# A 320-byte unused buffer ahead of the gather slots of a deformable-convolution and mixture-of-experts kernel

## The chip, the cores and the metric

The kernel runs on one core of a Trainium2 chip. The metric is the device time of one execution in microseconds; of several executions the median is given. An execution that was taken by the hardware profiler gives the rows below.

## The reference

One "metaformer" layer on an image tensor x of shape 2 x 256 x 96 x 96 (18,432 pixels of 256 channels), all in fp32:

```python
x = x + deform_conv_bn_relu(ln_c(x), w_off, b_off, w_dcn, b_dcn, gamma, beta)
t = to_tokens(x)
t = t + moe(ln_t(t), router_w, w1, b1, w2, b2)      # 8 experts, top 2, out = tokens + sum of gated expert outputs
x = from_tokens(t)
```

The part that matters here is the deformable convolution. A 3x3 convolution gives every pixel, for each of nine taps, an offset (dy, dx) and a mask. At the shifted place the normalised image is sampled bilinearly from its four neighbours:

```python
val = gather(y0, x0) * (wy0 * wx0) + gather(y0, x0 + 1) * (wy0 * wx1) \
    + gather(y0 + 1, x0) * (wy1 * wx0) + gather(y0 + 1, x0 + 1) * (wy1 * wx1)
sampled = val * mask
out = einsum('bckhw,ock->bohw', sampled, w_dcn)
```

So 18,432 x 9 samples are gathered, each of four corners of 256 channels. Batch normalisation over all pixels, a ReLU and the residual follow, and then the layer of experts.

## The kernel before

The kernel works in five stages, one after the other, on one core.

1. The image is normalised and written to a table in HBM, `patch_table`, whose rows of 2,048 bytes hold a pixel and the one below it (256 channels each). The offsets are computed on the way, and from them VectorE makes `index` and `weight`.
2. The gather stage. Pixels go in tiles of 128, one per partition. For each of 144 tiles and nine taps, GpSimd issues one indirect DMA: 128 descriptors, each of which reads two neighbouring rows of the table (four corners, 4,096 bytes) and writes them to one partition of a slot of the buffer `patch`. That is 1,296 gathers of 524,288 bytes. ScalarE multiplies the first corner by its weight into PSUM (L615), VectorE adds the other three (L850, the last of them into `blend`), TensorE transposes the result (L1236), ScalarE copies it to `samp` (L622), and TensorE multiplies it by the weights of the tap (L1249). Of the results, the first 12 groups of 512 pixels go through `cres` to HBM (SyncE's queue), the others stay in `base`.
3. Batch normalisation, residual, router, and a scatter of the tokens to the experts' rows (GpSimd).
4. 80 blocks of 512 rows go through the experts.
5. The last stage fetches the two expert rows of every token from HBM into `ygot`, adds them up, transposes them, and stores `out_y` from the buffer `res`.

The order around the gathers is set by ten slots and by semaphores. These lines issue them:

```python
for n in range(SAMPLES):
    ...
    if n >= SLOTS:
        pool.wait_ge(slot_free, n - SLOTS + 1)
    pool.indirect_dma_start(
        patch[:, n % SLOTS, :], None, table[0:ENTRIES],
        bass.IndirectOffsetOnAxis(ap=index[:, tile, k:k + 1], axis=0),
    ).then_inc(gathered[n % SLOTS], 16)
```

ScalarE waits on `gathered` for its slot, and VectorE's last addition for a sample raises `slot_free`. So up to ten gathers are under way or in use.

Buffers lie in SBUF in the order in which they are entered, a scope over the one that was closed before it. `base` starts at byte 20,032 of each partition and is 147,456 bytes long, `gates` follows with 1,152, and then comes the scope `s2` of the gather stage: `patch` (10 slots of 4,096 bytes) at byte 168,640, `blend` at 209,600, `samp` at 213,696 and `cres` at 217,792. Each of these four starts 192 bytes past a multiple of 512, and so does each slot. When `s2` is closed, the buffers of the later stages are laid over it from byte 168,640 on. `ygot` starts at byte 169,792 and `res` at 202,560, which are 64 bytes past a multiple of 256.

Of the kernel before, what the change touches and what calls it, by code (L numbers as in the profile page):

```python
# [16 lines left out]
F32 = mybir.dt.float32  # L17
# [7 lines left out]
P = 128  # L25
# [61 lines left out]
def build_metaformer(nc, x, w_off, b_off, w_dcn, b_dcn, gamma, beta, router, experts,  # L87
# [13 lines left out]
    with ExitStack() as ctx:  # L101
        def sb(name, shape, dt=F32, scope=ctx):
            return scope.enter_context(nc.sbuf_tensor(name, shape, dt))
# [73 lines left out]


        s2 = ExitStack()
        patch = sb("patch", [P, SLOTS, PATCH], F32, s2)  # L180
        blend = sb("blend", [P, 2, ST, C], F32, s2)
        samp = sb("samp", [P, 2, HALVES, SP_PIX], F32, s2)
# [1280 lines left out]
```

## Time and profile before

| | |
|---|---|
| time, median of 3 runs | 3387.34 us (3386.28 to 3392.96) |
| the profiled execution's own time | 3391.53 us |
| its span, first to last instruction | 3389.6 us |
| gather stage: first gather issued, last addition begun | 401.7 us, 2120.0 us |
| busy in the span: TensorE, VectorE, ScalarE, GpSimd | 84%, 76%, 48%, 54% |

Busy shares are those of an average over five unlike stages. "DMA share" is the busy time of the core's 16 DMA engines over 16 times the stretch; a little over 1 is possible, since packets on one engine overlap at their ends. A wait is put down to what ended it.

### The profile page before, as it was taken

To read this page: it belongs to the slowest core of one execution; us is meant where nothing else is said; L and a number is where in the kernel's file an instruction comes from. 1 tells how busy PE (TensorE), PEld (TensorE's weight loads), DVE (VectorE), ACT (ScalarE), POOL (GpSimd) and SP (SyncE) were. 2 spreads that over 40 slices of the span, in tenths; PEclk is the share of its full clock that TensorE was granted. 3 is DMA by queue.
4 is the path that set the end of the run, shared out by engine and by line. 5 is a ranking of instruction groups with operands and counts; after the bars stand their busy time and mean duration, and the time that the engine had idled before them with its cause. 6 is when DMAs were issued, how large, how long until landed. Compare 5 with 4: busy or idle time off the path is not lost.

```text
span 3389.6 us, 52298 instructions
## 1 busy us (share of the span) xinstructions
PE 2843.2 (84%) x14193; PEld 2134.8 (63%) x14193; DVE 2566.2 (76%) x8017; ACT 1612.8 (48%) x3249; POOL 1815.2 (54%) x1908
## 2 busy tenths in 40 slices
PE   1999699999999999999999999655553999999954
PEld 1666376666666667666667676333333888888844
DVE  2666799999999999999999999677773444444456
ACT  0444355555555555555555555565551232222234
POOL 0000177676767777777777776177775444444410
PEclk6999899999999999999999999677776999999978
DMA  5566399999999999999999999444434767777789
GB/s 161 177 180 179 130 389 410 408 405 406 404 404 405 402 403 405 403 403 404 404 404 404 403 402 384 148 148 134 144 117 136 218 215 211 217 212 215 216 315 386
DMA packets 333036, 1009.47 MB, mean 298 GB/s; under 512 B 44492, under 2 KB 66764, under 8 KB 332716
## 3 DMA queue, kind: packets, MB, share of 16 engines
q0 software_dynamic: 215808, 759.59, 56.9%
q1 hardware_dynamic: 117036, 247.65, 23.7%
q8 instruction: 81, 1.33, 0.2%
q14 instruction: 111, 0.91, 0.1%
HBM read 859.65 MB, written 147.42 MB: 297 GB/s over the span
## 4 chain that ended last, share of the span: by engine, by line
DMA 35%; PE 25%; DVE 16%; ACT 9%; issue 7%; POOL 6%; SPq 2%; ACTq 0%; POOLq 0%; DVEq 0%
DMA patch<-patch_table,index 28%; PE banks L1363 8%; DVE banks L850 7%; PE banks L1353 6%; PE banks L1195 6%; DVE blend L850 4%; POOL patch L516 4%; DMA out_y<-res 3%; POOL patch_table L527 3%; DMA patch_table<-tok,to_row 2%; ACT banks L615 2%; PE banks L1344 2%; ACT tok L686 1%; ACT hid L725 1%; PE banks L1284 1%
## 5 line engine op out<-in xcount | busy, mean ns | idle before, releaser
L516 POOL DMA_INDIRECT patch<-patch_table,index x1296 | 1215.2, 938 | 894.3 <-DVE bnmv L864 401.3
L1249 PE MATMUL banks<-samp,wdcn 128*128 128x256 f32 x5184 | 1227.0, 380 | 0.0
L850 DVE SCALAR_TENSOR_TENSOR banks<-patch,weight,banks 128x256 f32<-128x256 f32 x2592 | 1118.4, 483 | 82.0 <-ACT banks L615 40.7
L1249 PEld LDWEIGHTS banks<-samp,wdcn 128*128 128x128 f32 x5184 | 935.5, 190 | 100.6
L615 ACT ACTIVATE banks<-patch,weight 128x256 f32<-128x256 f32 x1296 | 619.1, 478 | 713.6 <-DMA patch<-patch_table,index 517.6
L1236 PE MATMUL banks<-ident,blend 128*128 128x128 f32 x2592 | 479.2, 294 | 139.6 <-DVE blend L850 107.3
L850 DVE SCALAR_TENSOR_TENSOR blend<-patch,weight,banks 128x256 f32<-128x256 f32 x1296 | 561.0, 474 | 0.0
L1236 PEld LDWEIGHTS banks<-ident,blend 128*128 128x128 f32 x2592 | 262.8, 141 | 448.0 <-issue 337.8
L544 POOL DMA_INDIRECT results<-yrow,dest_i x320 | 306.8, 959 | 346.7 <-DVE yrow L1100 269.8
L527 POOL DMA_INDIRECT patch_table<-tok,to_row x288 | 293.0, 1017 | 185.5 <-DVE to_row L1038 104.2
L622 ACT ACTIVATE samp<-banks 128x512 f32<-128x512 f32 x648 | 374.5, 578 | 12.6 <-PE banks L1249 12.0
L1363 PE MATMUL banks<-wexp,hid 128*128 128x256 f32 x1280 | 306.9, 382 | 4.8
L1353 PE MATMUL banks<-xT,wexp 128*128 128x256 f32 x1280 | 292.2, 382 | 2.1 <-DMA wexp<-in_experts 2.1
L1353 PEld LDWEIGHTS banks<-xT,wexp 128*128 128x128 f32 x1280 | 245.0, 191 | 36.5 <-issue 2.5
L1363 PEld LDWEIGHTS banks<-wexp,hid 128*128 128x128 f32 x1280 | 230.4, 190 | 39.6 <-ACT hid L725 14.1
L725 ACT ACTIVATE hid<-banks,wexp 128x256 f32<-128x256 f32 x320 | 129.8, 472 | 246.6 <-PE banks L1353 246.1
L1100 DVE TENSOR_TENSOR yrow<-banks,wexp 128x512 f32<-128x512 f32 x160 | 110.6, 691 | 167.1 <-PE banks L1363 162.4
L1195 PE MATMUL banks<-xpad,woff 128*96 (+1 forms) x576 | 203.5, 503 | 15.1 <-ACT zsh L571 15.1
L1093 DVE COPY xT<-banks 128x512 f32<-128x512 f32 x160 | 109.6, 685 | 138.4 <-PE banks L1344 138.4
L725 ACT ACT_TABLE_LOAD x40 | 51.3, 1283 | 264.4 <-PE banks L1353 264.4
L1195 PEld LDWEIGHTS banks<-xpad,woff 128*96 128x96 f32 x576 | 91.1, 165 | 107.7 <-issue 107.7
L771 DVE BATCH_NORM_STATS2 lnst<-banks 96x6 f32<-96x256 f32 x192 | 68.2, 414 | 112.4 <-PE banks L1175 112.4
(164 smaller groups left out, 2331.5 us busy)
## 6 DMA issues: line engine op xcount, KB each, us to landing
wexp<-in_experts SPq DMA_DIRECT2D x80, 641.0 KB, 4.2
xrow<-patch_table SPq DMA_DIRECT2D x160, 258.0 KB, 2.8
ygot<-results SPq DMA_DIRECT2D x72, 512.0 KB, 7.2
patch_table<-xn SPq DMA_DIRECT2D x48, 576.0 KB, 3.4
patch<-patch_table,index POOLq DMA_INDIRECT x1296, 9.0
xin<-in_x SPq DMA_DIRECT2D x48, 384.0 KB, 3.8
xx<-in_x SPq DMA_DIRECT2D x36, 512.0 KB, 5.0
out_y<-res SPq DMA_DIRECT2D x36, 512.0 KB, 6.4
```

The costliest lines, as they stand in the source:

```text
L516: pool.indirect_dma_start(patch[:, n % SLOTS, :], None, table[0:ENTRIES], bass.IndirectOffsetOnAxis(ap=index[:, tile, k:k + 1], axis=0),). ...
L527: pool.indirect_dma_start(rows, bass.IndirectOffsetOnAxis(ap=to_row[:, q, a * MT + t:a * MT + t + 1], axis=0), tok[:, q, t, :], None).then ...
L544: pool.indirect_dma_start(results, bass.IndirectOffsetOnAxis(ap=dest_i[:, s, u, j:j + 1], axis=0), yrow[:, u, j], None).then_inc(y_out[u], 16)
L615: nc.scalar.activation(acc_ps[n % ACCS], patch[:, n % SLOTS, 0:C], ACT.Copy, scale=weight[:, tile, k, 0:1]).then_inc(prod_done, 1)
L622: nc.scalar.activation(samp[:, t % 2], st_ps[t % 2], ACT.Copy).then_inc(samp_ready, 1)
L725: last = nc.scalar.activation(hid[:, u, m], h_ps[u][:, m], ACT.Gelu, bias=b1s[:, s, m:m + 1])
L850: ins = nc.vector.scalar_tensor_tensor(blend[:, t % 2, j] if c == CORNERS - 1 else acc, patch[:, n % SLOTS, c * C:(c + 1) * C], weight[:, ...
L1195: last = nc.tensor.matmul(z_ps, woff[:, h, dy].rearrange("p b j -> p (b j)"), xpad[:, h, bass.ds((row + dy) * WP, ROWS * WP)], start=(dy = ...
L1236: last = nc.tensor.transpose(st_ps[t % 2][:, h, j * P:(j + 1) * P], blend[:, t % 2, j, h * P:(h + 1) * P], ident[:])
L1249: last = nc.tensor.matmul(cv_ps[g % 2][:, m], wdcn[:, h, k, m * P:(m + 1) * P], samp[:, t % 2, h], start=(k == 0 and h == 0 and m == 0), s ...
L1353: last = nc.tensor.matmul(h_ps[u][:, m], w1s[:, s, h, m * P:(m + 1) * P], xT[:, u, h], start=(h == 0), stop=(h == HALVES - 1))
L1363: last = nc.tensor.matmul(y_ps[u][:, j], hid[:, u, h, j * P:(j + 1) * P], w2s[:, s, h], start=(h == 0), stop=(h == HALVES - 1))
```

## The change

One buffer is entered at the head of the scope `s2`, and nothing uses it:

```diff
         s2 = ExitStack()
+        sb("pad_to_512", [P, 80], F32, s2)
         patch = sb("patch", [P, SLOTS, PATCH], F32, s2)
         blend = sb("blend", [P, 2, ST, C], F32, s2)
         samp = sb("samp", [P, 2, HALVES, SP_PIX], F32, s2)
         cres = sb("cres", [P, 2, HALVES, 2 * SP_PIX], F32, s2)
         s2.close()
```

80 fp32 numbers are 320 bytes in each partition. `patch` then starts at byte 168,960, which is 330 x 512, `blend` at 209,920, `samp` at 214,016 and `cres` at 218,112, all multiples of 512; a slot is eight times 512 bytes, so every slot begins at one. The four buffers end 320 bytes later than before. Every other buffer keeps its address, in SBUF and in HBM. The instructions of each engine, their order and their waits are the same, one for one; the lines of the code below the new one are numbered one higher.

## Rows read from the trace of the kernel before

**Rows 1.** The page: busy time of each engine; then DMA by fortieths of the span.
```profile
PE 2843.2 (84%) x14193; PEld 2134.8 (63%) x14193; DVE 2566.2 (76%) x8017; ACT 1612.8 (48%) x3249; POOL 1815.2 (54%) x1908
...
DMA  5566399999999999999999999444434767777789
```

**Rows 2.** Stretches of the gather stage: length, busy us by engine, TensorE's clock, DMA share, GB/s.
```profile
core 0: us, PE busy (x) PEld busy (x) DVE busy (x) ACT busy (x) POOL busy (x), PEclk, DMA share, GB/s
440.00:460.00 20.00, 19.25 (x102) 15.50 (x100) 19.77 (x51) 12.28 (x27) 14.99 (x16) 1.00 1.03 409
...
500.00:600.00 100.00, 92.70 (x455) 68.40 (x454) 94.38 (x236) 58.09 (x122) 70.55 (x77) 1.00 1.03 410
1000.00:1500.00 500.00, 468.69 (x2300) 347.63 (x2300) 477.87 (x1192) 295.87 (x620) 358.68 (x384) 1.00 1.02 404
1500.00:2000.00 500.00, 469.09 (x2308) 348.44 (x2306) 479.19 (x1199) 295.01 (x618) 359.89 (x385) 1.00 1.02 404
```

**Rows 3.** Who waited for whom, 1000 to 2000 us: us in total, times, longest.
```profile
ACT banks L615 <- DMA patch<-patch_table,index: 315.4, 611, 1.5
...
POOL patch L516 <- DVE blend L850: 154.6, 362, 1.3
...
DVE banks L850 <- ACT banks L615: 19.4, 39, 0.8
```

**Rows 4.** The chain that ended last, 1000 to 2000 us, by line.
```profile
by line: DMA patch<-patch_table,index 56.9%; DVE banks L850 14.1%; DVE blend L850 8.7%; POOL patch L516 8.1%; issue 7.0%; ACT banks L615 4.0%; DVE stats L858 1.4%
```

**Rows 5.** DMA, 1000 to 2000 us: GB/s by fortieths; a queue's packets, MB, share; landing time.
```profile
GB/s 406 405 402 406 404 402 406 402 403 399 400 406 403 408 400 408 401 408 392 409 406 404 403 405 406 398 405 405 407 401 408 389 409 407 406 405 403 402 402 407
...
q0 software_dynamic: 110455, 402.20, 101.6%
...
patch<-patch_table,index POOLq DMA_INDIRECT x768, 9.0
```

**Rows 6.** The same for 440 to 460 us: the gathers' queue and their landing time.
```profile
q0 software_dynamic: 2240, 8.16, 102.2%
...
patch<-patch_table,index POOLq DMA_INDIRECT x16, 7.9
```

**Rows 7.** The tile patch: instructions with duration in ns (min/median/max), first and last start.
```profile
L850 DVE SCALAR_TENSOR_TENSOR banks<-patch,weight,banks x2592: 469/483/491, 421.7 to 2119.2; 128x256 f32<-128x256 f32 x200
L516 POOL DMA_INDIRECT patch<-patch_table,index x1296: 932/937/1313, 401.7 to 2108.9; - x186
L615 ACT ACTIVATE banks<-patch,weight x1296: 458/478/489, 406.2 to 2117.9; 128x256 f32<-128x256 f32 x186
L850 DVE SCALAR_TENSOR_TENSOR blend<-patch,weight,banks x1296: 468/474/478, 423.3 to 2120.0; 128x256 f32<-128x256 f32 x186
```

**Rows 8.** Stretches of the last stage, columns as in rows 2.
```profile
3320.00:3330.00 10.00, 6.05 (x27) 5.34 (x28) 6.33 (x15) 5.44 (x9) 0.00 (x0) 0.50 1.04 415
3330.00:3340.00 10.00, 6.62 (x35) 5.64 (x34) 7.46 (x18) 4.65 (x8) 0.00 (x0) 0.67 1.03 415
3340.00:3350.00 10.00, 4.29 (x36) 3.88 (x36) 6.09 (x15) 4.42 (x8) 0.00 (x0) 1.00 1.04 416
3350.00:3360.00 10.00, 4.76 (x26) 3.81 (x24) 6.87 (x17) 5.45 (x9) 0.00 (x0) 0.68 1.03 414
3360.00:3370.00 10.00, 7.09 (x36) 6.14 (x36) 6.93 (x17) 4.16 (x7) 0.00 (x0) 0.64 1.03 416
```

**Rows 9.** DMA of the last stage, 3340 to 3380 us: its queue, and what it moved.
```profile
q1 hardware_dynamic: 5905, 16.36, 102.0%
...
ygot<-results SPq DMA_DIRECT2D x18, 512.0 KB, 6.8
out_y<-res SPq DMA_DIRECT2D x11, 512.0 KB, 6.4
```

**Rows 10.** The tile ygot: VectorE's instructions of the same kind, columns as in rows 7.
```profile
L1152 DVE SCALAR_TENSOR_TENSOR ygot<-ygot,gates,base x144: 475/479/488, 3248.2 to 3380.6; 128x256 f32<-128x256 f32 x144
L1157 DVE SCALAR_TENSOR_TENSOR ygot<-ygot,gates x72: 476/482/486, 3249.9 to 3381.6; 128x256 f32<-128x256 f32 x72
```

## The prediction

> **What bounds the kernel now.** I read the page first. Its busy shares name TensorE, but they are a mean over five stages, and the line of DMA shares below them shows a block of 20 fortieths at 9 or more [rows 1]. That block is the gather stage, and it is the only stage in which the buffers of the change exist. So I cut this stage into stretches. From 1000 to 2000 us nothing changes from one half to the next: DMA share 1.02, 404 GB/s, VectorE busy for 957.06 of 1000 us (477.87 + 479.19), TensorE's clock at its full level [rows 2]. DMA and VectorE both look full, and what decides between them is who waits for whom. ScalarE, which reads a gathered slot first, stands 315.4 us waiting for the gather's data. VectorE stands only 19.4 us waiting for ScalarE, and GpSimd 154.6 us for VectorE to give a slot back [rows 3]. The chain agrees: 56.9% of this stretch is the DMA of the gathers, against 14.1% and 8.7% for the two forms of VectorE's L850 [rows 4].
>
> It remains to ask whether the DMA is short of rate or of requests. A gather lands 9.0 us after its issue [rows 5], while a gather is finished every 1.30 us (below). So about seven gathers stand in the queue at any moment, and the 16 engines are never without work. The gather stage is bound by the rate at which the DMA engines move data, with VectorE about 4% behind.
>
> **The numbers that price a change here.** In 1000 us the gathers' queue moved 402.20 MB [rows 5]. A gather is 524,288 bytes, so one takes 524.288 / 402.20 = 1.3036 us. There are 1,296 of them [rows 7], so 0.01 us on each is 13 us on the kernel. Nothing outside the stage overlaps with it, so what is won or lost here appears in full at the end.
>
> The floor under a faster gather is VectorE. It spent 957.06 us on the 768 samples of this stretch [rows 2, 5], 1.2462 us for each, batch statistics included. Only 1.3036 - 1.2462 = 0.0574 us can be won before VectorE becomes the bound, 0.0574 x 1,296 = 74 us in all.
>
> **The change part by part.** It adds no instruction, removes none and moves none past another; no queue gets a new entry and no wait is added. So there is no issue time to add up. What it does is to shift the destination of the gathers, and the operands of the engines that read `patch`, `blend`, `samp` and `cres`, by 320 bytes.
>
> The readers first. VectorE's additions from `patch` take 483 and 474 ns [rows 7]. The same operation of the same size on `ygot`, which lies at another offset (64 past a multiple of 256, not 192), takes 479 and 482 ns [rows 10]. One set reads PSUM too, the other SBUF alone, and the four medians lie within 9 ns, so I see no price of an offset. I cost the readers at nothing. What covers this is the slack between 1.2462 and 1.3036: three additions of a sample would each have to grow by 0.0574 / 3 = 19 ns before VectorE sets the pace, and each ns beyond that would cost 3 x 1,296 = 3.9 us. ScalarE, at 295 of 500 us, has far more room [rows 2].
>
> Then the writes, where the bound is. The trace of before holds no gather into a slot that begins at a multiple of 512, so I bound its price from both sides.
>
> The most favourable row is the last stage. There the DMA share is also 1.02 to 1.04, so the engines are full, and they move 414 to 416 GB/s, 415.2 as a mean of five stretches [rows 8]. If the whole gap to the gathers were due to their offset, an aligned gather would take 524.288 / 415.2 = 1.2627 us: 0.0409 x 1,296 = 53 us less. But this row argues against that reading. `ygot` and `res`, which those transfers write and read, begin 64 bytes past a multiple of 256, so they are no better placed than the slots are, and still they run 3% faster. By engine time it is the same: 640 engine-us x 1.020 / 16.36 MB = 39.9 engine-us per MB there [rows 9], 16,000 x 1.016 / 402.20 = 40.4 in the gathers [rows 5]. An offset as such does not hold a transfer at 404 GB/s. What else differs is that the gathers read scattered rows and that their descriptors come from GpSimd's software queue, and the change touches neither.
>
> A second row is the gather stage itself, early. From 440 to 460 us the queue moved 8.16 MB in 20 us, 408.0 GB/s or 1.2850 us for a gather, with the DMA share at 1.03 [rows 2, 6]. The slots lay where they lie later. So the same offset allows 408, and the 1.4% lost afterwards is something else. If alignment took that something away, it would be worth 0.0186 x 1,296 = 24 us.
>
> The unfavourable bound is the slowest fortieth of the steady stretch, 389 GB/s [rows 5]: 524.288 / 389 = 1.3478 us, or +57 us over the stage.
>
> Between these ends I take the row that is nearest, transfers into and out of offset buffers that are no slower than the gathers, and put the effect at 0. The sum is 3391.5 us for the profiled execution as for one after; the median of the runs lies 4.2 us under that execution's own time, and I forecast on it: 3387.3 us.
>
> A rule of the Trainium skill speaks against this. "DMA: Bandwidth & Descriptors", in "How a descriptor splits into AXI transactions", says that a transaction must start at a multiple of 256 bytes, so that a descriptor which starts elsewhere begins with a transaction whose leading bytes are moved for nothing. By my estimate from that page, 4,096 bytes at 192 past a multiple need 134 beats of 32 bytes in place of 128, 4.7% more, which would bring the gather from 1.3036 to about 1.245 us, just at VectorE's floor. The page words it for reads, and here the offset is on the write side, in SBUF. The rows of the last stage, whose offset of 64 should cost extra beats too, do not show it.
>
> **The rivals.** *The offset is part of the gathers' price* (faster). For it: they run at 404 GB/s where full engines elsewhere reach 415. Against it: the last stage's offset, and the early 408. It gives between 3387.3 - 24 = 3363 us, when only the late loss goes, and 3387.3 - 53 = 3334 us, when the gathers reach the last stage's rate.
>
> *The offset costs more than that, and VectorE becomes the bound.* An aligned write would then be 4.4% or more cheaper and ScalarE would wait for no data; the stage stops at VectorE's 1.2462 us, 3387.3 - 74 = 3313 us. For it speaks only that the DMA engines, at 1.02, turn any shorter packet into time at once [rows 5]; against it speak the same rows as above. This is where the skill's rule on 256 bytes would lead.
>
> *Alignment makes the writes slower.* With every slot at a multiple of 512, all 16 engines begin and end their packets at the same place within 512 bytes, where VectorE and ScalarE begin their reads too. If they got in each other's way in SBUF, the gather rate would fall, and since the DMA is the bound it would tell at once: below 400.6 GB/s (1.3036 + 0.0052 us) the kernel is slower by 0.2%. At 389 GB/s it would take 3387.3 + 57 = 3445 us. For it: in the steady stretch, with VectorE at 96%, the rate is 1.4% under that of 440 to 460 us. Against it: VectorE was at 19.77 of 20 us then as well [rows 2], and all slots already shared one offset.
>
> "SBUF — State Buffer" of the Trainium skill says in its opening section that engine ports and DMA ports are separate and cannot contend; by that rule the last rival has no mechanism. No row here isolates it.
>
> *The change doesn't do what it says*: not a real case, since the addresses follow from the sizes of the buffers ahead.
>
> **How the numbers follow.** About 0.2%, 6.8 us, is what a measurement of this kernel can tell from no change. No change within that: 0.67. Faster by the near part of the first rival, 7 to 30 us: 0.15. Its far part, towards 53 us: 0.05. VectorE's floor: 0.05. Slower: 0.08. So faster 0.25, same 0.67, slower 0.08. The range takes in the likeliest case and the near part of the first rival, and leaves out the far part, VectorE's floor and the slow rival, 0.18 together: from 3355 us (24 us off, and the run-to-run scatter below that) to 3397 us (the highest run shown, 3393, and half as much scatter again).
>
> **What the profile after would show.** If I am right: from 1000 to 2000 us the gathers' queue again at 402 MB give or take 2, DMA share 1.02, landing 9.0 us, ScalarE waiting some 315 us for data, VectorE at 957 us, L850 at 483 and 474 ns. If the first rival is right: 408 to 415 MB in such a stretch, VectorE at 970 to 990, ScalarE's wait for data shorter and its wait for VectorE longer. If VectorE's floor is reached: VectorE near 1000 of 1000 us, DMA share under 1, landing time well under 9.0 us, since the queue runs empty. If the slow rival is right: under 400 MB, or L850 longer by tens of ns. I would be wrong above all if writes at an offset cost something only for scattered 4,096-byte packets of the software queue, which the last stage's rows cannot exclude.

## The result, and the profile after

The changed kernel takes 3353.8 us (median of 4 runs, 3345.6 to 3357.0) against 3387.9 us before (median of 4): a ratio of 0.9893, interval 0.9873 to 0.9914. It is 34 us faster. I had forecast no change, with a range that began at 3355 us.

The profiled execution after has a span of 3355.2 us. The gathers' DMA from 1000 to 2000 us, with the columns of [rows 5]:

```profile
q0 software_dynamic: 113287, 412.51, 101.9%
...
patch<-patch_table,index POOLq DMA_INDIRECT x786, 8.4
```

The same engines, as full as before (101.9% against 101.6%), move 412.51 MB instead of 402.20. A gather takes 524.288 / 412.51 = 1.2710 us instead of 1.3036. A gather sends one packet of 4,096 bytes to each of 128 partitions. So the gain shows best as the mean time that one of 16 full engines gives to a packet: 16 x 4,096 / 402.20 = 162.9 ns before and 16 x 4,096 / 412.51 = 158.9 ns after. That is 4.1 ns for each packet, eight packets per gather and engine, 1,296 gathers: 42 us if the whole stage ran at the steady rates.

The 4.1 ns are a mean, and no fixed addition to every packet. The traces have each packet's own duration (ends overlap a little, so it is longer than the mean time above). From 1000 to 2000 us, 99% of the 4,096-byte packets take 159 ns or less after. Before, 41% take no longer than that, and 58% take 160 to 172 ns.

Stretches of the stage, columns as in [rows 2]:

```profile
440.00:460.00 20.00, 19.47 (x103) 15.54 (x101) 20.00 (x53) 12.43 (x27) 15.12 (x17) 1.00 1.03 419
500.00:600.00 100.00, 94.28 (x463) 69.36 (x462) 96.52 (x242) 59.08 (x124) 72.08 (x78) 1.00 1.03 419
1000.00:1500.00 500.00, 476.37 (x2360) 356.04 (x2359) 486.41 (x1223) 303.72 (x634) 368.12 (x393) 1.00 1.02 414
1500.00:2000.00 500.00, 476.41 (x2360) 355.97 (x2360) 487.40 (x1224) 302.65 (x634) 368.63 (x394) 1.00 1.02 413
```

The gain is there from the start of the stage. The first stretch moves 419 GB/s where it moved 409, so the early rate that I had taken for a rate without a price [rows 2, 6] carried the price too. VectorE is busy for 973.8 of 1000 us, against 957.1.

The instructions that touch `patch`, columns as in [rows 7]:

```profile
L851 DVE SCALAR_TENSOR_TENSOR banks<-patch,weight,banks x2592: 465/481/492, 421.5 to 2080.2; 128x256 f32<-128x256 f32 x200
L517 POOL DMA_INDIRECT patch<-patch_table,index x1296: 932/938/1309, 401.5 to 2070.1; - x186
...
L851 DVE SCALAR_TENSOR_TENSOR blend<-patch,weight,banks x1296: 465/473/479, 423.1 to 2081.0; 128x256 f32<-128x256 f32 x186
```

The instructions themselves are as long as before, within 2 ns. From the first gather's issue to the start of the last addition the stage took 2081.0 - 401.5 = 1679.5 us, against 1718.3. That is 38.8 us less, of which 34.4 arrive in the span: the rest of the profiled execution is 4 to 5 us longer after than before. The router's scatter accounts for it here:

```profile
L528 POOL DMA_INDIRECT patch_table<-tok,to_row x288: 956/961/1893, 2149.6 to 2553.1; - x144
```

Its first and last issue lie 403.5 us apart, before 399.0 (2188.3 to 2587.3). In the profiles of the runs below this distance is anywhere from 398 to 405 us, with offsets of both kinds at both ends, so I read nothing into it.

The waits, 1000 to 2000 us, in the order of [rows 3]:

```profile
ACT banks L616 <- DMA patch<-patch_table,index: 384.5, 730, 1.8
...
POOL patch L517 <- DVE blend L851: 122.1, 329, 1.2
...
DVE banks L851 <- ACT banks L616: 18.5, 31, 1.1
```

ScalarE's wait for the gather grew, although gathers land sooner (8.4 us, before 9.0). Beside that wait, ScalarE stood 93.1 us for VectorE's `blend` before and 8.8 us now; a wait is put down to what ended it last, and that is now more often the data. GpSimd's wait for a free slot fell from 154.6 to 122.1 us. The sum of one engine's waits for one thing does not measure who holds the stage back; the MB of a full queue do.

### The profile page after: what moved, and what is told of

Read it like the earlier page. It is cut to its first block, busy times and chain, and to the rows that moved or that the text cites. A ratio compares the mean times of both kernels' runs of the same rounds, so it can differ in the third digit from the quotient of the medians.

```text
span 3355.2 us, 52298 instructions
## 1 busy us (share of the span) xinstructions
PE 2831.9 (84%) x14193; PEld 2130.9 (64%) x14193; DVE 2558.2 (76%) x8017; ACT 1614.1 (48%) x3249; POOL 1822.7 (54%) x1908
## 4 chain that ended last, share of the span: by engine, by line
DMA 29%; PE 25%; DVE 21%; POOL 8%; issue 8%; ACT 7%; SPq 2%; ACTq 0%; POOLq 0%; DVEq 0%
DMA patch<-patch_table,index 22%; DVE banks L851 11%; PE banks L1364 9%; PE banks L1354 6%; DVE blend L851 6%; PE banks L1196 6%; POOL patch_table L528 4%; POOL patch L517 4%; DMA out_y<-res 3%; DMA patch_table<-tok,to_row 2%; PE banks L1345 2%; ACT banks L616 1%; ACT hid L726 1%; ACT tok L687 1%; ACT zsh L572 1%
## 5 line engine op out<-in xcount | busy, mean ns | idle before, releaser
L851 DVE SCALAR_TENSOR_TENSOR banks<-patch,weight,banks 128x256 f32<-128x256 f32 x2592 | 1111.5, 482 | 50.3 <-ACT banks L616 36.4
L851 DVE SCALAR_TENSOR_TENSOR blend<-patch,weight,banks 128x256 f32<-128x256 f32 x1296 | 560.5, 473 | 0.0
```

What stands on the lines that cost most here:

```text
L851: ins = nc.vector.scalar_tensor_tensor(blend[:, t % 2, j] if c == CORNERS - 1 else acc, patch[:, n % SLOTS, c * C:(c + 1) * C], weight[:, ...
```

## The experiments

All times are compared with the kernel before on the same chip. Behind each ratio stands its 95% interval; the ratio comes from all executions of both kernels and can differ a little from the quotient of the two medians. The runs ask in turn which buffer counts, which offset, whether the engines take part, and why the last stage misled me.

**Which buffer.** In the first run the slots alone get the new offset; a second unused buffer keeps the other three 192 bytes past a multiple of 512. In the second run all but the slots get it.

```diff
+        sb("pad_a", [P, 80], F32, s2)
         patch = sb("patch", [P, SLOTS, PATCH], F32, s2)
+        sb("pad_b", [P, 48], F32, s2)
```

> Only the gather slots move to a multiple of 512 (patch); blend, samp and cres keep their old place, 192 bytes past one. Theory 1 (the start of the DMA's destination sets the price): like the changed kernel, about 34 us faster than before, the gathers' queue at 412 to 413 MB in the stretch from 1000 to 2000 us. Theory 2 (the place of what the engines read and write sets it): like before, 402 MB, within 7 us of 3388.

Measured: 3356.2 us, ratio 0.9899 (0.9882 to 0.9915). Its gathers, 1000 to 2000 us:

```profile
q0 software_dynamic: 113205, 412.22, 101.9%
```

```diff
         patch = sb("patch", [P, SLOTS, PATCH], F32, s2)
+        sb("pad_b", [P, 80], F32, s2)
```

> The gather slots stay 192 bytes past a multiple of 512; blend, samp and cres move to multiples of 512. Theory 1: like before, 402 MB in the stretch, within 7 us of 3388. Theory 2: 15 to 34 us faster.

Measured: 3391.8 us against 3390.7, ratio 0.9998 (0.9988 to 1.0007).

```profile
q0 software_dynamic: 110404, 402.02, 101.6%
```

The whole gain is in the place of the gather slots. Where `blend`, `samp` and `cres` lie makes no difference that shows (at most 0.12%, by the interval), so theory 2 falls.

**Which offset.** The unused buffer gets 64, 128, 192 or 32 bytes in place of 320 (`[P, 16]`, `[P, 32]`, `[P, 48]`, `[P, 8]`).

> All four buffers 256 bytes past a multiple of 512, so at a multiple of 256. If the price goes by multiples of 256 bytes: as fast as the changed kernel, 412 MB, about 3354 us. If only a multiple of 512 helps: 402 to 407 MB, 3371 to 3388 us.

Measured: 3356.4 us, ratio 0.9901 (0.9884 to 0.9917).

```profile
q0 software_dynamic: 113210, 412.23, 101.9%
```

> All four buffers 64 bytes past a multiple of 256, which is where the last stage's buffer ygot lies. If every start off a multiple of 256 costs the same: like before, 402 MB, within 7 us of 3388. If the place of ygot is harmless, as my prediction took it to be from the last stage's rate: near the changed kernel, 410 MB or more, about 3360 us or less.

Measured: 3390.1 us against 3390.7, ratio 1.0002 (0.9992 to 1.0011).

```profile
q0 software_dynamic: 110444, 402.17, 101.5%
```

> All four buffers 128 bytes past a multiple of 256. If only a multiple of 256 is free (theory 1 as it stands): like before, 402 MB in the stretch from 1000 to 2000 us, within 7 us of 3390. If a multiple of 128 is enough: 412 MB, about 3355 us.

Measured: 3388.3 us against 3391.7, ratio 0.9990 (0.9981 to 1.0000).

```profile
q0 software_dynamic: 110526, 402.47, 101.7%
```

> All four buffers 224 bytes past a multiple of 256, so at a multiple of 32 but not of 64. If any start off a multiple of 256 costs the same, as 64 and 192 did: 402 MB, within 7 us of 3390. If the price goes by how many pieces the odd ends make, or by 64-byte lines: under 400 MB, slower than 3397 us.

Measured: 3397.4 us against 3391.7, ratio 1.0013 (1.0004 to 1.0023).

```profile
q0 software_dynamic: 110314, 401.69, 101.6%
```

A multiple of 256 bytes is what counts; 256 does as well as 512. Off it, 64, 128 and 192 cost the same. The kernel whose buffers start 224 past, off a multiple of 64, was 0.13% slower than before, and neither reading of that expectation is met in full. In its profile the gather stage is 2.3 us longer than before (402.3 to 2122.9 us), and the scatter's issues lie 403.1 us apart, within the spread named above. So some 2 us at most are shown to be the gathers' own.

**Do the engines take part?** VectorE adds only the fourth corner, once for an offset of 192 and once with the slots at a multiple of 512. The second and third corners are left out of the result.

```diff
-                    for c in range(1, CORNERS):
+                    for c in range(CORNERS - 1, CORNERS):
...
-                            if c == 1:
+                            if c == CORNERS - 1:
```

> Slots 192 past a multiple of 512 as before, and VectorE adds only the fourth corner, so two of its three additions for a sample are left out. If the price of the offset lies in the DMA engines and their path alone: still 402 MB and landing near 10 us or more, since more slots wait in the queue. If it comes from VectorE reading SBUF at the same time: 408 to 413 MB.

Measured (one execution): 3374.9 us. Gathers from 1000 to 2000 us, then an early stretch and the first half of that one, with VectorE's busy time as the third that is given:

```profile
q0 software_dynamic: 111378, 405.57, 102.0%
...
patch<-patch_table,index POOLq DMA_INDIRECT x773, 11.5
```

```profile
500.00:600.00 100.00, 90.49 (x457) 69.42 (x456) 39.06 (x85) 58.32 (x122) 71.75 (x77) 1.00 1.03 410
1000.00:1500.00 500.00, 459.23 (x2311) 352.16 (x2309) 199.07 (x428) 296.14 (x620) 361.12 (x386) 1.00 1.03 408
```

> The same with slots at a multiple of 512. If the changed kernel is held by the DMA alone: 412 to 414 MB as with all three additions. If VectorE, at 974 of 1000 us, holds it back by now and then: 416 to 420 MB.

Measured (one execution): 3339.2 us.

```profile
q0 software_dynamic: 114333, 416.31, 102.2%
...
patch<-patch_table,index POOLq DMA_INDIRECT x793, 10.8
```

```profile
500.00:600.00 100.00, 92.26 (x467) 71.06 (x466) 40.13 (x86) 59.56 (x126) 74.31 (x80) 1.00 1.03 419
1000.00:1500.00 500.00, 472.04 (x2378) 362.67 (x2377) 204.88 (x440) 304.63 (x639) 369.96 (x396) 1.00 1.02 417
```

With VectorE at 199 and 205 of 500 us the two still stand 405.57 to 416.31 MB apart: 161.6 and 157.4 ns a packet, 4.2 ns, as with all three additions (4.1). So the price does not come from VectorE's additions.

Both rates are nearly 1% above those with all additions. The first expectation had not foreseen that (405.57 MB lies between its two readings); the second had it as VectorE holding the stage back. But VectorE's load alone does not do it. From 500 to 600 us the rates are the same with one addition as with three, 410 and 410 GB/s with the slots 192 past, 419 and 419 with aligned ones, with VectorE at 40% or at some 95%. What parts them later is a few long packets. From 440 to 600 us, 0.1 to 0.2% of the 4,096-byte packets take over 200 ns in all four kernels. From 1000 to 2000 us it is 0.9% before and 0.6% after the change, 0.4% and 0.3% with one addition, and such a packet takes some 430 ns. With all additions they are the larger part of what the rate loses in the course of the stage, at either offset. What makes them long is not shown: with one addition VectorE does less, but slots also come free sooner and more gathers are under way (they land after 11.5 and 10.8 us instead of 9.0 and 8.4).

**Why was the last stage no witness?** Ahead of it, 160 extra loads of 512 KB go from `results` into `ygot` from SyncE's queue and then, once those are over, 160 more from GpSimd's. No engine computes meanwhile; GpSimd's busy time below is the issuing. The runs with such bursts were executed once each.

```diff
+                def burst(q, done):
+                    for n in range(BURST):
+                        if n >= FETCHES:
+                            q.wait_ge(done[n % FETCHES], 16 * TOP * (n // FETCHES))
+                        for a in range(TOP):
+                            q.dma_start(ygot[:, n % FETCHES, a * MT:(a + 1) * MT], ...).then_inc(done[n % FETCHES], 16)
...
+                burst(sp, sp_burst)
...
+                burst(pool, pool_burst)
```

> The kernel of before, with 160 extra loads of 512 KB ahead of the last stage, no store beside them: the same results rows into ygot, first from SyncE's queue, then as many from GpSimd's software queue, four of ygot's slots in turn, all starting 64 past a multiple of 256. They add some 200 us for each queue. If the price of an offset comes out wherever all 16 engines only write SBUF: both bursts at 401 to 406 GB/s. If only the software queue pays it: SyncE's burst at 412 or more, GpSimd's at 401 to 406. If it needs scattered reads: both at 412 or more.

Stretches of SyncE's burst and of GpSimd's, with `ygot` 64 past a multiple of 256:

```profile
3310.00:3400.00 90.00, 0.00 (x0) 0.00 (x0) 0.00 (x0) 0.00 (x0) 0.00 (x0) 0.50 1.03 410
3500.00:3600.00 100.00, 0.00 (x0) 0.00 (x0) 0.00 (x0) 0.00 (x0) 39.43 (x76) 0.50 1.03 410
```

> The same with ygot and res at multiples of 512: both bursts at 412 to 420 GB/s under every one of these readings. The difference to the run at 64 is the price of the offset for each queue.

The same with 192 unused bytes ahead of `ygot`, which puts it at a multiple of 512:

```profile
3310.00:3400.00 90.00, 0.00 (x0) 0.00 (x0) 0.00 (x0) 0.00 (x0) 0.00 (x0) 0.50 1.03 420
3500.00:3600.00 100.00, 0.00 (x0) 0.00 (x0) 0.00 (x0) 0.00 (x0) 41.89 (x81) 0.50 1.03 420
```

410 against 420 GB/s, on either queue: 159.8 and 156.0 ns a packet, 3.8 ns. Plain loads of contiguous rows into the very buffer that I took for a free one pay as the gathers do. (I had put the rate at 64 lower, at 401 to 406 GB/s; the bursts are faster than the gathers' steady rate at both offsets.) The price needs neither scattered reads nor the software queue.

And yet moving `ygot` and `res` in the changed kernel shows no gain:

```diff
         sb("pad_to_512", [P, 80], F32, s2)
...
+        sb("pad_y", [P, 48], F32, sf)
         ygot = sb("ygot", [P, FETCHES, TOP * MT, C], F32, sf)
```

> The changed kernel with 192 unused bytes ahead of ygot too, so that ygot and res of the last stage begin at multiples of 512. If the last stage pays for its offset as the gathers did, 2.5% of its 140 us: 3 to 4 us below the changed kernel. If loads mixed with stores do not pay: the same as the changed kernel, within 2 us.

Measured: 3357.1 us, ratio 0.9890 (0.9871 to 0.9909). A stretch of its last stage:

```profile
3280.00:3300.00 20.00, 10.04 (x64) 8.72 (x63) 13.92 (x34) 9.13 (x16) 0.00 (x0) 0.79 1.04 416
```

> The changed kernel itself, on the same chip as the run with ygot and res moved as well: ratio to before 0.987 to 0.991.

Measured: 3357.2 us, ratio 0.9894 (0.9878 to 0.9911). The same stretch:

```profile
3280.00:3300.00 20.00, 11.62 (x60) 9.93 (x60) 13.65 (x32) 10.19 (x18) 0.00 (x0) 0.66 1.04 416
```

The times alone could not show the 3 to 4 us in question, as either interval is wider than that. The rates are equal, 416 GB/s, and the packets say the same. In the kernel before, from 3340 to 3376 us, those of 4,096 bytes take 159.1 ns on average and those of 2,048 take 84.3; with `ygot` and `res` aligned, from 3290 to 3340 us, it is 159.0 and 84.1. So the last stage pays next to nothing for its offset.

The last stage loads and stores at once, so two more runs take its kinds of transfer apart, on SyncE's queue with eight under way and nothing else running: 96 stores of 4,096 bytes a partition, 192 loads of 2,048 bytes a partition, then 64 loads and 64 stores of 4,096 in turn.

```diff
+                burst("store", [store_of(n, n % FETCHES) for n in range(96)])
+                burst("short", [(ygot[:, n % 4, n // 4 % 4 * 2:n // 4 % 4 * 2 + 2], rows_of(n, 2)) for n in range(192)])
+                burst("mixed", [load_of(n // 2) if n % 2 == 0 else store_of(n // 2, 2 + n // 2 % 2) for n in range(128)])
```

> The kernel of before with three bursts on SyncE's queue ahead of the last stage, ygot 64 past a multiple of 256: stores only (4,096 bytes of ygot from each partition to HBM), short loads only (2,048 bytes to each partition), and loads and stores of 4,096 bytes in turn. If only writes into SBUF pay for the offset: stores as fast as at a multiple of 512. If each load packet pays once, whatever its length: the short loads lose twice the share that long ones lost, 4 to 5%. If a load pays by the byte: 2.4%, as the long ones. Loads and stores in turn: no loss, as the last stage's moved buffers suggest; a loss of 1 to 1.2% if loads pay there too and that run could not show it.

Stretches of the stores, the short loads, and the two in turn, at the offset of 64:

```profile
3300.00:3360.00 60.00, 0.00 (x0) 0.00 (x0) 0.00 (x0) 0.00 (x0) 0.00 (x0) 0.50 1.02 406
3410.00:3490.00 80.00, 0.00 (x0) 0.00 (x0) 0.00 (x0) 0.00 (x0) 0.00 (x0) 0.50 1.05 387
3550.00:3650.00 100.00, 0.00 (x0) 0.00 (x0) 0.00 (x0) 0.00 (x0) 0.00 (x0) 0.50 1.03 420
```

> The same with ygot at a multiple of 512: the rates to compare with; short loads near 400 GB/s, long stores near 420, loads and stores in turn near 416 to 420.

At a multiple of 512:

```profile
3300.00:3360.00 60.00, 0.00 (x0) 0.00 (x0) 0.00 (x0) 0.00 (x0) 0.00 (x0) 0.50 1.03 420
3410.00:3490.00 80.00, 0.00 (x0) 0.00 (x0) 0.00 (x0) 0.00 (x0) 0.00 (x0) 0.50 1.05 406
3550.00:3650.00 100.00, 0.00 (x0) 0.00 (x0) 0.00 (x0) 0.00 (x0) 0.00 (x0) 0.50 1.03 420
```

Stores alone pay too, 406 against 420 GB/s (161.4 and 156.0 ns a packet, 5.4 ns), against the reading that only writes into SBUF do. Short loads lose 387 against 406, 4.7%: 84.7 and 80.7 ns, again 4.0 ns. So the mean price goes by the packet and not by the byte. And loads and stores in turn lose nothing: 420 at either offset. That settles why the last stage ran free: it loads and stores at once.

## Why the prediction was wrong, point by point

**The bound** was right: the gather stage is held by the DMA engines' rate. Shorter packets became time at once, and the DMA share stayed at 1.02. So was the lever, 13 us of the kernel for 0.01 us of a gather: 0.0326 us on each of 1,296 would be 42 us, and the stage gained 38.8, as the first 40 gathers are issued at the same pace in both traces.

**The readers at nothing** was right. L850 (now L851) takes 481 and 473 ns, before 483 and 474, and moving only `blend`, `samp` and `cres` gave 0.9998.

**The writes at nothing** is the step that failed. I put the offset's effect on the gathers at 0; it was 0.0326 us a gather, 38.8 us of the stage. I wrote: "An offset as such does not hold a transfer at 404 GB/s", because the last stage's transfers "are no better placed than the slots are, and still they run 3% faster". The row was read rightly and is no witness. It shows loads and stores together, 18 and 11 of them [rows 9], and together they pay nothing for an offset (420 and 420), while either alone does (410 and 420, 406 and 420). The gathers are loads alone.

The row's packets do not match the gathers' either. It moved 16.36 MB in 5,905 packets [rows 9], the gathers 402.20 MB in 110,455 [rows 5], because the stores' packets have 2,048 bytes. Short packets move fewer GB/s even when aligned (406 against 420). So 415 GB/s was the rate of a mixture that paid nothing, and not what an offset buffer allows to loads of 4,096 bytes. A fair row would have had to match the direction of the traffic and the packets' size as well as the share, and I know of no such stretch in the trace of before. That should have kept the chance of the faster rival well above a quarter.

The way to be wrong that I named above all, a price that only scattered packets of the software queue pay, was not it either: contiguous loads from SyncE's queue pay too (410 and 420).

**The early 408 GB/s** failed for another reason: it was the same transfer at the same offset, so it could show that something else costs 1.4% later (the long packets, for the larger part), but not that the offset costs nothing. With aligned slots the early stretch rose by as much as the late one: 419 from 409, 413 or 414 from 404.

**The rivals.** The first one happened, between its two bounds of 24 and 53 us, though by neither of its readings: not the late loss alone, and not the last stage's rate as a goal. Of its signs, the gathers' MB and VectorE's busy time came as named; ScalarE's wait for data was to be shorter, and grew from 315.4 to 384.5 us. That the time lies only 1 us below my range says nothing for the mechanism I chose, for the range reached so far down because of this rival. The floor by VectorE did not decide; VectorE is at 974 of 1000 us and the DMA still full. The slow rival has nothing for it: aligned slots were faster, and the price is there with two of VectorE's three additions gone and with no engine computing. That agrees with "SBUF — State Buffer" of the Trainium skill, whose opening section says that engine ports and DMA ports cannot contend.

**The rule that I set aside.** "DMA: Bandwidth & Descriptors" of the Trainium skill, "How a descriptor splits into AXI transactions", gave the right boundary, 256 bytes. The runs agree with it there: 256 past a multiple of 512 is free, and 64, 128 and 192 are not. They do not agree with a price by bytes moved for nothing, as I estimated it: 134 beats for 128 would be 4.7%, 2.5% was measured, and offsets of 64 and 192 cost the same (402.17 and 402.20 MB). Its count of transactions, one more for a descriptor of either length, fits the mean price, which is about 4 ns for loads of both. That the extra transaction is the cause is not shown, and a fixed price for it does not fit the single packets, of which 41% take no longer at 192 past than aligned ones. I dismissed the rule because that page of the Trainium skill words it for reads; here its boundary holds for writes into SBUF and for reads from it.

What stays open is by what mechanism traffic in both directions hides the price, and why some packets pay it and others do not. The runs show that it is so, not why.

## What to carry to other kernels

Where a stage keeps all DMA engines full in one direction, begin the SBUF side of its packets at a multiple of 256 bytes: here it was worth 2.5% of the gathers' time with packets of 4,096 bytes and 4.7% of the rate in a burst of 2,048, and 64 unused bytes bought it as well as 320 (0.9901 and 0.9893). Where loads and stores shared the engines, it bought nothing. Where the engines have slack it was not tried. And before a row of another stage is taken as proof that a suspect costs nothing, check that it matches the stage in question in direction and packet size too, not only in how full the engines are.

## What the runs showed of the hardware that I had not expected

- A packet's mean price for starting off a multiple of 256 bytes in SBUF is 3.8 to 4.2 ns for loads (4,096 bytes: 162.9 to 158.9 ns in the gathers, 159.8 to 156.0 in a burst; 2,048 bytes: 84.7 to 80.7), on the software queue and on SyncE's, and 5.4 ns for stores, tried on SyncE's alone.
- It is no fixed addition: in the gathers 192 past a multiple, 41% of the packets take no longer than aligned ones (159 ns), and 58% take 160 to 172 ns.
- The price vanishes when loads and stores take turns: 420 GB/s at either offset.
- In the course of the stage the gathers lose some 1.4% of their rate at either offset (410 to 404 GB/s, 419 to 413 or 414), and about half of that or less with one addition in place of three (410 to 406 or 408, 419 to 417). Packets of over 200 ns grow with it, from 0.1 to 0.2% of all to as much as 0.9%; their cause is open.
